# Attention: the second maxima product of a cycle moved behind the third and fourth score

## The diff under test

`form_two` made both masks and then both products, between the second and the third score. Now `form_one` makes mask and product of the first in that place, and mask and product of the second behind the fourth score, ahead of the weighing. The ring's order of jobs, and VectorE's and ScalarE's orders, stay as they are.

```diff
-                def form_two(quad, i):
+                def form_one(quad, i):
                     if i == 0:
                         pe.wait_ge(loaded[quad % OPS], LOADS * (quad // OPS + 1))
                     free(JOB["form", quad, i])
-                    first = mask(quad, i)
-                    free(JOB["form", quad, i + 1])
-                    second = mask(quad, i + 1)
-                    form(quad, i, first)
-                    form(quad, i + 1, second)
+                    form(quad, i, mask(quad, i))
...
                         scores(QH * cycle + h)
                     ahead, pair = (cycle + LEAD) // NU, (cycle + LEAD) % NU
                     if 0 <= ahead < QUADS:
-                        form_two(ahead, 2 * pair)
+                        form_one(ahead, 2 * pair)
                     for h in range(2 if 0 <= cycle < CYCLES else 0):
                         scores(QH * cycle + 2 + h)
+                    if 0 <= ahead < QUADS:
+                        form_one(ahead, 2 * pair + 1)
                     if 1 <= cycle <= CYCLES:
                         weigh(cycle - 1)
```

## The computation

```python
# block 0: latent attention
q_lat = jnp.einsum('bhtd,hdl->bhtl', q, k_eff)
attn = jnp.einsum('bhtl,bsl->bhts', q_lat, c_kv) / math.sqrt(hs)
attn = jnp.where(causal_mask[None, None], -jnp.inf, attn)
attn = jax.nn.softmax(attn, axis=-1)
ctx = jnp.einsum('bhts,bsl->bhtl', attn, c_kv)
# block 1: attention with rotary positions
scores = jnp.einsum('bhqd,bhkd->bhqk', q, k)
scores = jnp.where(causal, -jnp.inf, scores)
weights = jax.nn.softmax(scores / jnp.sqrt(jnp.float32(dh)), axis=-1)
out = jnp.einsum('bhqk,bhkd->bhqd', weights, v)
```

## The kernel as it stood

| | |
|---|---|
| time before, median of 3 | 1689.37 us (1688.85 to 1692.61) |
| profiled execution, its own time | 1686.99 us |
| its span | 1685.2 us |
| busy: PE, DVE, ACT, POOL | 80%, 77%, 55%, 30% of the span |
| granted TensorE clock, mean | 0.889 of full speed |
| L957 DVE reduction of two banks to neg_two | x480, mean 1078 ns |
| L1120 ACT exponential, 128x512 | x1152, mean 596 ns |
| L1370 PE scores | 358.3 us busy, x1536 |
| L1390 PE weighing | 314.9 us busy, x3072 |
| L1327 PE maxima products | 182.4 us busy, x1536 |
| L1315 PE masks | 107.2 us busy, x1024 |

### Profiler output for the unedited kernel

How to read it: one execution, slowest core, us unless ns; L and a number is a source line. 1 busy time by engine, 2 the same in 40 slices (tenths; PEclk the granted TensorE clock), 3 DMA queues, 4 the chain that set the end, 5 groups by cost and what they waited for, 6 DMA issues and landing times. The chain is left out here.

```text
span 1685.2 us, 44961 instructions
## 1 busy us (share of the span) xinstructions
PE 1340.6 (80%) x18054; PEld 655.5 (39%) x18054; DVE 1290.8 (77%) x4158; ACT 922.1 (55%) x1702; POOL 511.8 (30%) x955
## 2 busy tenths in 40 slices
PE   5568998888888888888889989999653766777667
PEld 3323333333333323333333333333222664555656
DVE  1277786886787778678777867775289999999996
ACT  2127677667766665766676767767542223332223
POOL 3314234444553554454343333223300000000000
PEclk9559999999999989999999999999976667787668
DMA  6432212201410221131022122110000000000000
GB/s 155 136 118 94 79 58 86 86 30 66 133 32 30 86 86 43 42 122 52 30 86 92 53 86 86 46 42 2 1 1 1 3 11 10 10 3 10 11 10 15
DMA packets 76461, 90.16 MB, mean 53 GB/s; under 512 B 9165, under 2 KB 56598, under 8 KB 75806
## 3 DMA queue, kind: packets, MB, share of 16 engines
q1 hardware_dynamic: 71786, 84.86, 15.9%
q10 hardware_dynamic: 4468, 2.43, 0.5%
HBM read 46.62 MB, written 39.86 MB: 51 GB/s over the span
## 5 line engine op out<-in xcount | busy, mean ns | idle before, releaser
L1120 ACT ACTIVATE probs<-psum 128x512 f32<-128x512 f32 x1152 | 621.8, 596 | 282.0 <-PE psum L1370 279.1
L957 DVE TENSOR_REDUCE neg_two<-psum 128x2 f32<-128x1024 f32 (+3 forms) x480 | 495.6, 1078 | 164.7 <-PE psum L1327 164.0
L1370 PE MATMUL psum<-qop,kop 112*128 112x512 bf16 (+7 forms) x1536 | 358.3, 334 | 12.2 <-ACT probs L1120 11.8
L880 POOL TENSOR_SCALAR_AFFINE_SELECT probs<-probs 128x256 f32<-128x256 f32 (+1 forms) x640 | 228.1, 363 | 380.6 <-ACT probs L1120 366.9
L1390 PE MATMUL psum<-probs,vop 128*32 128x512 f32 (+3 forms) x3072 | 314.9, 505 | 4.1 <-ACT out_sb L1127 3.5
L957 DVE TENSOR_REDUCE neg_max<-psum 128x2 f32<-128x768 f32 (+3 forms) x224 | 194.1, 915 | 101.6 <-PE psum L1327 101.1
L1327 PE MATMUL psum<-kop,qop 48*128 48x512 bf16 (+3 forms) x1536 | 182.4, 337 | 39.5 <-DVE Y L999 17.6
L1370 PEld LDWEIGHTS psum<-qop,kop 112*128 112x128 bf16 (+1 forms) x1536 | 108.6, 98 | 240.0 <-ACT probs L1120 159.4
L2176 PE MATMUL psum<-x_wts,x_hot_a 64*64 64x16 f16 x7168 | 99.5, 194 | 105.5 <-issue 87.4
L1315 PE MATMUL psum<-mask_a,ident 128*128 128x128 bf16 x1024 | 107.2, 225 | 82.9 <-DVE neg_two L957 41.0
L2176 PEld LDWEIGHTS psum<-x_wts,x_hot_a 64*64 64x64 f16 x7168 | 93.9, 144 | 113.6 <-issue 93.8
(11 more groups left out here) (234 smaller groups left out, 1638.8 us busy)
## 6 DMA issues: line engine op xcount, KB each, us to landing
q_products<-p_parts SPq DMA_DIRECT2D x28, 384.0 KB, 3.3
k_products<-p_parts SPq DMA_DIRECT2D x28, 384.0 KB, 3.7
qop<-q_products SPq DMA_DIRECT2D x64, 144.0 KB
kop<-k_products SPq DMA_DIRECT2D x62, 144.0 KB
qop<-q_products SPq DMA_DIRECT2D x64, 96.0 KB
kop<-k_products SPq DMA_DIRECT2D x62, 96.0 KB
q_products<-p_parts SPq DMA_DIRECT2D x14, 256.0 KB, 3.4
k_products<-p_parts SPq DMA_DIRECT2D x14, 256.0 KB, 3.7
```

The lines of the kernel that those rows point to most:

```text
L880: nc.gpsimd.affine_select(out=block_of, in_=block_of, compare_op=ALU.is_ge, fill=0.0, base=0, pattern=[[0, block_of.shape[1]], [1, P]], ch ...
L957: ins = nc.vector.tensor_reduce(dst, ring_pair(job)[:, :, at:at + len(pairs) * w] .rearrange("p b (i k) -> p b i k", k=w), AX.X, ALU.max, ...
L1120: nc.scalar.activation(probs[:, n % PBUF, :], score[n % SCORES], ACT.Exp, scale=float(DH) ** -0.5).then_inc(exped, 1)
L1370: last = nc.tensor.matmul(score[n % SCORES][:, at:at + wide], kop[quad % OPS][rows, place(h), key * P:(key + 1) * P], qop[quad % OPS][rows ...
```

## Measured

Faster: a run takes 2.3% less time than it did.

The changed kernel took 1651.99 us (median of 4, 1646.62 to 1653.93) beside 1690.42 us of the kernel before (median of 4): a ratio of 0.9767, 95% interval 0.9739 to 0.9795, or 38 us less. In a later series beside other runs of the kernel before it took 1647.3 us, ratio 0.9763 (0.9743 to 0.9783).

What follows compares the result with a forecast made beforehand. The TensorE queue was taken to set the attention stage's pace, stretched by the pair of maxima products. Terms -63 + 26 + 5 = -32 us gave 1657 us, range 1628 to 1688 us.

Steps and rivals of the forecast that it cites:

- this loop: Attention stage: the first product also waits for the previous cycle's second reduction, then VectorE waits for it; 0.54 us at 614.97.
- The move behind the scores: Attention stage: the second product comes two scores later, about 0.5 us, hiding most of its wait, after a division too.
- The idle time saved: TensorE before mask and maxima products, 130 to 1180 us: two thirds of 94.9 us idle come back, 63 us.
- The change of matmul kind: TensorE, attention stage: one more change in each of 288 cycles at 0.09 us, adding 26 us in all.
- The nearer scores: Third and fourth score come nearer to the exponentials freeing their banks; 5 us added for cycles where ScalarE has other work first.
- The strongest way to a slower kernel: Attention stage: only -31 us idle returns, changes cost 26 us, ScalarE waits 29 us: 1713 us; slower by over 0.2% 0.13.

## Looking back

### Why the prediction was nearly right, and what it left out

The forecast was 1657 us, 32 us less than before; 1651.99 us were measured, 38 us less.

**The main cause.** In the kernel before, TensorE waited for the PSUM pair of the second maxima product before it made the first one. That pair came free only when VectorE had finished the reduction of the second product of the cycle before, so VectorE ended both reductions, then idled until the first product was made, and the two engines ran in turns. The change lets each product wait for its own pair. With nothing but that done, and both products left between the second and third score, the kernel took 0.973 of the time before (0.9686 to 0.9774). With the second's wait put back ahead of the first product there, it took 0.9964 (0.995 to 0.9979), beside 0.9763 for the changed kernel in the same series (0.9767 in the first). The two places of the second product do not differ measurably, so of 2.4% the early wait made about 2.0% (34 us), and the second's mask ahead of the first product the other 0.36% (6 us). VectorE shows it too: its idle time before the reductions to neg_two was 164.7 us in the kernel before, 104.8 us in the changed kernel, 98.3 us with own waits in the old place, and 151.2 us with the wait put back. The prediction named this loop, and named it rightly as what stretches TensorE's queue.

**The move behind the scores** was the prediction's other half: the second product, made two scores later, was to find most of its wait over. The wait does shrink, but the kernel is no faster for it. With own waits and both products in the old place, TensorE waited 38.9 us before masks and products from 130 to 1120 us, in the changed kernel 22.6 us; but the changed kernel waited 24.6 us before scores, the other 11.4 us. Most of what the place hides comes back before the scores, and the times do not differ measurably (0.973 and 0.9767 of the time before, with overlapping intervals). With the second product behind the fourth score but the waits left as before, the kernel took 1.0048 of the time before (1.0028 to 1.0069), slower.

**The idle time saved.** I predicted that 63 of the 94.9 us that TensorE sat idle before masks and products would be saved. In the same stretch, 130 to 1180 us, 72.3 us were (94.9 to 22.6 us). Left out was the lead-in before 130 us, which my rows did not cover: the same loop ran there with no scores between, and it became 10.0 us shorter (first exponential at 102.2 us after, 112.2 us before). By the pages of both kernels, over the whole span, idle time before masks and products fell from 122.4 us (82.9 + 39.5) to 36.4 us (31.6 + 4.8): 86.0 us.

**The change of matmul kind**, between the 48-row products and the other matmuls, was predicted at 0.09 us each, one more in each of 288 cycles, 26 us in all. The price had been read off one pair of scores with the weighing behind them, and it is right for TensorE: 0.095 us by thin products put between two scores (0.45 us against 0.26 us from score to score), and 27.5 us more busy time in the kernel that moved the second product and left the waits, so had one more change in each cycle. In the changed kernel TensorE's busy time rose by 21.9 us (1340.6 to 1362.5 us). But the move is not alone in adding changes: with own waits in the old place a second's mask, in 5 of 9 cycles, comes between the two products and adds two, by the kernel's order 320 in all against 288, and the busy time rose by 19.6 us (to 1360.2 us). So both places pay about the same. The Trainium skill, TensorEngine Tiling (Array Packing), section Key Properties, says that changing the tiling mode drains TensorE. The trace agrees that a change costs time, 0.45 us against 0.26 us between two scores; it does not show the mode.

**The nearer scores**, predicted at 5 us, were mis-sized. Idle time before scores rose from 12.2 to 29.1 us, before the weighing from 4.1 to 10.5 us, 23.3 us together. Not all of it is the place: with both products left in the old place the two came to 15.0 and 10.1 us, 8.8 us more than before, so the move accounts for 14.5 us.

The sum by measured terms: -86.0 + 21.9 + 23.3 = -40.8 us, against 40.4 us between the spans; predicted were -63 + 26 + 5 = -32 us. That the measured sum closes proves little, since busy and idle time of TensorE make up the span. The idle time that went and the idle time that reappeared elsewhere were both put too low, and the errors partly cancelled: that the total came within 7 us is in part luck. The strongest way to a slower kernel had been that only a third of the idle time is saved and the rest reappears before other matmuls; it did not happen: 23.3 of 86.0 us reappeared so.

A busy share taken as the time that the work needs misleads here: TensorE's rose from 80% to 83% of a shorter span. The Trainium skill, Perfetto Trace Analysis, section Identifying the Most-Contended Engine, says that the busy share of pipelined matmuls does not tell how near the engine is to its limit. The trace agrees that busy time depends on the order: the maxima products, made in two stretches instead of one, count 51.2 us more busy time (182.4 to 233.6 us) for the same 1536 matmuls, while TensorE as a whole has 21.9 us more.

### What to carry to other kernels

When an in-order engine makes two buffers for a slower reader, place the wait for a buffer right ahead of the work that writes it, its mask included; a wait for the second buffer in front of the first one's work turns a double buffer into turns between two engines. Look for it in the reader's idle time, best in a stretch where nothing else hides it. Before moving work to hide a wait, try the wait alone in its right place: here that, with the mask it guards, was the whole gain.

### What the runs showed that was not expected

Work added to TensorE in each cycle did not come through in full. A thin product of the kind of the maxima products, put between the first two scores of each of 288 cycles, makes 576 changes of kind at 0.095 us each on the engine (55 us), but the kernel took only 15.3 us longer than with a thin product of the scores' own kind. That one (0.03 us each, 617.12 to 617.15 in its timeline, 9 us in all) cost nothing measurable beside the changed kernel (0.9725 and 0.9763 of the time before). So the changed kernel, with TensorE 91% busy from 300 to 600 us, is not bound by TensorE alone: with the changes added, the waits before scores and masks shrank by 22.8 us. The rest of the difference stays open. The runs of either kernel scatter over more than 10 us, and the two profiled runs, the slowest of the one and the fastest of the other, are 29.1 us apart in span (1667.3 and 1638.2 us), not 15.3.
